# Two-column pivot completion on VectorE, with selection, gap and sign work placed between its links

**Profiler page.** How to read it: one execution, slowest core, us unless ns; L and a number is a source line. 1 busy time by engine, 2 the same in 40 slices (tenths; PEclk the granted TensorE clock), 3 DMA queues, 4 the chain that set the end, 5 groups by cost and what they waited for, 6 DMA issues and landing times.

```text
span 643.3 us, 11505 instructions; the slowest of 8 cores (640.2 to 643.3 us)
## 1 busy us (share of the span) xinstructions
PE 415.3 (65%) x2336; PEld 323.3 (50%) x2336; DVE 557.2 (87%) x3566; ACT 323.5 (50%) x1060; POOL 227.2 (35%) x713
## 2 busy tenths in 40 slices
PE   1888877776666554443278581760136999999993
PEld 1666655555444332221167571640034788888861
DVE  2888899999999999999898999999964889999982
ACT  0455454555555555554387571130003677778873
POOL 6444444444444444333334320000001144444443
PEclk9999999999999999999995576555556999999996
DMA  6900000000000000000000000000000001110112
GB/s 92 220 6 1 2 2 1 2 2 2 1 3 1 2 1 2 2 1 2 1 1 2 2 1 0 2 1 1 0 1 1 1 1 32 32 25 23 31 48 61
DMA packets 7110, 9.74 MB, mean 15 GB/s; under 512 B 2317, under 2 KB 2949, under 8 KB 7039
## 3 DMA queue, kind: packets, MB, share of 16 engines
q1 hardware_dynamic: 7039, 9.01, 6.2%
HBM read 5.07 MB, written 3.93 MB: 14 GB/s over the span
## 4 chain that ended last, share of the span: by engine, by line
DVE 42%; PE 27%; POOL 13%; issue 9%; ACT 7%; POOLq 0%; ACTq 0%; DVEq 0%
DVE inv_pivots L555 7%; DVE Qt L559 5%; PE bank L1194 5%; PE bank L1233 5%; POOL A L951 4%; ACT urow_outer L1024 4%; PE bank L1199 4%; DVE refl L383 4%; PE bank L1200 3%; PE bank L1201 3%; POOL mcol L948 3%; POOL refl L955 2%; DVE piv L640 2%; DVE reflect_cols L383 2%; DVE inv_piv L636 2%
## 5 line engine op out<-in xcount | busy, mean ns | idle before, releaser
L1045 ACT ACTIVATE refl<-refl,scale_back 118x1 f32<-118x1 f32 (+58 forms) x118 | 34.7, 294 | 86.1 <-DVE scale_back L477 86.1
L1211 PE MATMUL bank<-ident,mcol 118*118 118x118 f32 (+58 forms) x118 | 38.6, 327 | 47.6 <-POOL mcol L948 46.1
L1233 PE MATMUL bank<-ident,refl 119*119 119x119 f32 (+58 forms) x118 | 38.9, 330 | 46.2 <-POOL refl L955 45.9
L948 POOL TENSOR_SCALAR mcol<-refl 118x1 f32<-118x1 f32 (+58 forms) x118 | 33.6, 284 | 94.5 <-DVE reflect_cols L440 52.8
L555 DVE RECIPROCAL inv_pivots<-Qt 120x14 f32<-120x14 f32 x354 | 60.7, 213 | 0.3
L951 POOL TENSOR_TENSOR A<-A,urow_outer 118x118 f32<-118x118 f32 (+58 forms) x118 | 36.0, 305 | 57.1 <-ACT urow_outer L1024 57.1
L559 DVE TENSOR_TENSOR Qt<-Dl,inv_pivots 120x14 f32<-120x14 f32 x354 | 49.0, 174 | 0.0
L1194 PE MATMUL bank<-refl,reflect_cols 119*119 119x2 f32 (+58 forms) x236 | 42.8, 250 | 7.0 <-DVE reflect_cols L383 2.2
L1024 ACT ACTIVATE urow_outer<-bank,mcol 118x118 f32<-118x118 f32 (+58 forms) x118 | 36.1, 306 | 21.2 <-POOL mcol L948 19.0
L1211 PEld LDWEIGHTS bank<-ident,mcol 118*118 118x118 f32 (+58 forms) x118 | 17.5, 148 | 57.7 <-POOL mcol L948 57.0
L1233 PEld LDWEIGHTS bank<-ident,refl 119*119 119x119 f32 (+58 forms) x118 | 17.7, 150 | 56.3 <-POOL refl L955 56.2
(11 more groups left out here) (421 smaller groups left out, 1519.1 us busy)
## 6 DMA issues: line engine op xcount, KB each, us to landing
x_all<-in_x_dram SPq DMA_DIRECT2D x4, 960.0 KB, 17.8
out_dram<-o SPq DMA_DIRECT2D x16, 240.0 KB, 2.4
w_s<-in_L_gnn_W_dram SPq DMA_DIRECT2D x2, 256.0 KB
b_s<-in_L_gnn_b_dram SPq DMA_DIRECT2D x1, 240.0 KB
wo_s<-in_L_gnn_wo_w_dram SPq DMA_DIRECT2D x1, 60.0 KB
gwb<-in_L_gnn_g_w_dram SPq DMA_DIRECT2D x1, 60.0 KB
phb<-in_L_gnn_ph_w_dram SPq DMA_DIRECT2D x1, 60.0 KB
thb<-in_L_gnn_th_w_dram SPq DMA_DIRECT2D x1, 60.0 KB
```

Of the source, the lines that this page charges most:

```text
L948: pool.tensor_scalar(mcol[0:n, :], refl[0:n, GAP_COL, n - 1:n], -0.5, refl[0:n, D_COL, n - 1:n], ALU.mult, ALU.subtract).then_inc(nm_ready, 1)
L1045: act.activation(refl[0:r, U_BESIDE, r - 1:r], refl[0:r, U_HAT, r - 1:r], ACT.Copy, scale=scale_back[0:r, k + 1:k + 2]).then_inc(beside_re ...
L1211: te.transpose(bank[7][0:n, 0:n], mcol[0:n, :].broadcast_to([n, n]), ident[0:n, 0:n]).then_inc(mrow_done, 1)
L1233: te.transpose(bank[3][0:n, 0:n], refl[0:n, A_COLUMN, n - 2:n - 1].broadcast_to([n, n]), ident[0:n, 0:n]).then_inc(old_diagonal_done, 1)
```

**Old kernel.**

- time, median of 3 runs: 645.88 us (645.63 to 646.29)
- the profiled execution's own time: 645.03 us
- its span on the slowest core (core 4): 643.3 us
- spans of the eight cores: 640.2 to 643.3 us
- VectorE (DVE) busy: 557.2 us, 87%
- TensorE (PE) busy: 415.3 us, 65%
- granted TensorE clock, mean of core 4: 0.881
- granted TensorE clock, 426.4 to 490 us: 0.50
- the stretch of the change, first pivot to the batch loop's first VectorE operation: 426.4 to 483.8 us
- VectorE busy in 426.4 to 451.0 us: 24.57 of 24.60 us

**Reference program.**

```python
# x: (128, 120, 512), adj: (120, 120) symmetric, float32
degv = A.sum(0) + A.sum(1) - diagonal(A)
dinv = degv ** -0.5
Ln = dinv[:, None] * (diag(degv) - A) * dinv[None, :]
_, U = eigh(Ln)                                   # 120 eigenvectors
h = relu(layernorm(x))
out = relu(einsum('vn,bvd->bnd', U, h) @ W1 + b1) @ W2 + b2
# g, theta, phi: 1x1 convolutions of out, max-pooled by 2 for g and phi
y = softmax(theta @ phi) @ g
z = batchnorm(conv(y)) + out
x = x + einsum('nv,bvd->bnd', U, z) + z
x = x + einsum('bnf,nm->bmf', relu(layernorm(x)), adj * adj) + l1_bias
```

**Patch.** The two scalar chains of the pivot completion become one chain of operations on both columns. Between its reciprocal and its subtraction, and between the subtraction and the next reciprocal, one operation each is placed: the selection from `Qt` in 30 pairs of pieces, the reciprocals of the selected pivots, parts of `q_piv`, the near flags, the widened gaps and their reciprocals, and the first sign rows. Near gaps are now widened by 2^100, so that their reciprocal needs no mask. The first half of the sign rows goes between the operations that form `z` and `tz`; the sign tree is written with fewer operations. `turned` waits for each of its two products by itself and does the halved product first. The eigenvalue row and the sign row come from a transpose of a broadcast column in place of a product with a diagonal matrix.

```diff
+    BIG = 2.0 ** 100
...
-            there = [here(), here()]
+            def pick(first_row, end_row):
+                rows = Qt[:, first_row:end_row, :, :].rearrange(every)
+                step(dve.tensor_tensor(rows, rows, choice[:, :].unsqueeze(1).broadcast_to([N, 2 * (end_row - first_row), F]), op=ALU.min))
+                mark['picked'] = here()
+
+            def keep_pick(first_row, end_row):
+                dve.wait_ge(dve_steps, mark['picked'])
+                step(dve.tensor_reduce(piv[:, first_row:end_row, :].rearrange("p i s -> p (i s)"),
+                                       Qt[:, first_row:end_row, :, :].rearrange(every), AX.X, ALU.max))
+                mark['picks_kept'] = here()
+
+            def invert_picks(first_row, end_row):
+                dve.wait_ge(dve_steps, mark['picks_kept'])
+                step(dve.reciprocal(inv_piv[:, first_row:end_row, :], piv[:, first_row:end_row, :]))
+
+            def flag_near(first, end):
+                dve.wait_ge(gap_ready, 3)
+                step(dve.tensor_scalar(near[:, first:end], far[:, first:end], NEAR * NEAR, BIG, ALU.is_le, ALU.mult))
+                mark['flagged'] = here()
+
+            def widen_near(first, end):
+                dve.wait_ge(dve_steps, mark['flagged'])
+                step(dve.tensor_tensor(gapinv[:, first:end], gap[:, first:end], near[:, first:end], op=ALU.add))
+                mark['widened'] = here()
+
+            def invert_gap(first, end):
+                dve.wait_ge(dve_steps, mark['widened'])
+                step(dve.reciprocal(gapinv[:, first:end], gapinv[:, first:end]))
+
+            def halve_near(first, end):
+                step(dve.tensor_scalar(nearhalf[:, first:end], near[:, first:end], 0.5 / BIG, None, ALU.mult))
+
+            def scale_diagonal(first, end):
+                step(dve.tensor_tensor(q_piv[:, first:end, :], dlv[:, first:end, :], inv_unit[:, first:end, :], op=ALU.mult))
+
+            def t7(r):
+                return cut_rows[:, r, 0:7]
+
+            lo_, hi_ = slice(LEAF - 1, 7 * LEAF, LEAF), slice(LEAF, 7 * LEAF + 1, LEAF)
+
+            def beside_reciprocal(t):
+                if t < 30:
+                    pick(2 * t, min(2 * t + 2, HALF - 1))
+                elif t < 45:
+                    invert_picks(4 * (t - 30), min(4 * (t - 30) + 4, HALF - 1))
+                elif t < 51:
+                    scale_diagonal(20 * (t - 45), 20 * (t - 45) + 20)
+                elif t == 51:
+                    step(dve.tensor_scalar(t7(1), Eb[:, lo_], 0.0, 2.0, ALU.is_ge, ALU.mult))
+                elif t == 53:
+                    step(dve.tensor_scalar(t7(1), t7(1), 1.0, None, ALU.subtract))
+                elif t == 55:
+                    step(dve.tensor_tensor(t7(2), t7(1), Eb[:, lo_], op=ALU.mult))
+
+            def beside_pivot(t):
+                if t < 30:
+                    keep_pick(2 * t, min(2 * t + 2, HALF - 1))
+                elif t < 33:
+                    flag_near(40 * (t - 30), 40 * (t - 30) + 40)
+                elif t < 36:
+                    widen_near(40 * (t - 33), 40 * (t - 33) + 40)
+                elif t < 51:
+                    invert_gap(8 * (t - 36), 8 * (t - 36) + 8)
+                elif t < 54:
+                    halve_near(40 * (t - 51), 40 * (t - 51) + 40)
+
+            last_pivot = here()
             for i in range(HALF, N):
-                for s in range(2):
-                    dve.wait_ge(dve_steps, there[s])
-                    step(dve.reciprocal(inv_piv[:, i - 1, s:s + 1], piv[:, i - 1, s:s + 1]))
-                    there[s] = here()
-                for s in range(2):
-                    dve.wait_ge(dve_steps, there[s])
-                    step(dve.tensor_tensor(piv[:, i, s:s + 1], late[:, i - HALF, s:s + 1], inv_piv[:, i - 1, s:s + 1], op=ALU.subtract))
-                    there[s] = here()
-            first = Qt[:, 0:HALF - 1, :, :].rearrange(every)
-            step(dve.tensor_tensor(first, first, choice[:, :].unsqueeze(1).broadcast_to([N, N - 2, F]), op=ALU.min))
+                dve.wait_ge(dve_steps, last_pivot)
+                step(dve.reciprocal(inv_piv[:, i - 1, :], piv[:, i - 1, :]))
+                inverted = here()
+                beside_reciprocal(i - HALF)
+                dve.wait_ge(dve_steps, inverted)
+                step(dve.tensor_tensor(piv[:, i, :], late[:, i - HALF, :], inv_piv[:, i - 1, :], op=ALU.subtract))
+                last_pivot = here()
+                beside_pivot(i - HALF)
             settle()
-            link(dve.tensor_reduce(piv[:, 0:HALF - 1, :].rearrange("p i s -> p (i s)"), first, AX.X, ALU.max))
-            link(dve.reciprocal(inv_piv[:, 0:HALF - 1, :], piv[:, 0:HALF - 1, :]))
 
 
             last_ = slice(0, N - 1)
             link(dve.tensor_scalar(kept_inv[:, last_, :], inv_piv[:, last_, :], PIVOT_CAP, -PIVOT_CAP, ALU.min, ALU.max))
-            step(dve.tensor_tensor(q_piv[:, :, :], dlv[:, :, :], inv_unit[:, :, :], op=ALU.mult))
             step(dve.tensor_scalar(cap_back[:, last_, :], kept_inv[:, last_, :], PIVOT_CAP, 1.0 / PIVOT_CAP, ALU.is_ge, ALU.mult))
...
+            step(dve.tensor_tensor(t7(4), q_piv[:, lo_, 0], t7(2), op=ALU.subtract))
+            dve.wait_ge(dve_steps, summed)
+            step(dve.tensor_tensor(z_up[:, :], z_up[:, :], dlv[:, :, 0], op=ALU.subtract))
+            middle_left = here()
+            step(dve.tensor_tensor(t7(5), q_piv[:, lo_, 1][:, ::-1], t7(2), op=ALU.subtract))
+            dve.wait_ge(dve_steps, middle_left)
+            step(stt(z_down[:, :], z_up[:, :], -1.0, z_up[:, :], ALU.mult, ALU.max))
+            magnitude = here()
+            step(dve.reciprocal(t7(4), t7(4)))
+            dve.wait_ge(dve_steps, magnitude)
+            step(dve.tensor_reduce(col(SMALLEST), z_down[:, :], AX.X, ALU.min))
...
+            whole = here()
+            dve.wait_ge(dve_steps, raised)
+            step(dve.tensor_tensor(t7(4), t7(4), t7(2), op=ALU.mult))
+            dve.wait_ge(dve_steps, whole)
             ttr(scratch[:, :], z[:, :], z[:, :], col(Z_SQUARED)).then_inc(pow_in, 1)
+            dve.wait_ge(pow_in, 3)
+
+            mass, spare = cut_rows[:, 0, 0:8], cut_rows[:, 11, 0:4]
+            quarters, halves = cut_rows[:, 8, 0:4], cut_rows[:, 9, 0:2]
+            link(dve.tensor_reduce(mass, scratch[:, :].rearrange("p (a b) -> p a b", b=LEAF), AX.X, ALU.add))
+            step(dve.tensor_reduce(quarters, mass.rearrange("p (a b) -> p a b", b=2), AX.X, ALU.add))
+            quartered = here()
             dve.wait_ge(powed, 3)
-            link(dve.tensor_scalar(z[:, :], z[:, :], col(Z_INV_NORM), None, ALU.mult))
+            step(dve.tensor_scalar(z[:, :], z[:, :], col(Z_INV_NORM), None, ALU.mult))
             mark['z'] = here()
+            dve.wait_ge(dve_steps, quartered)
+            step(dve.tensor_reduce(halves, quarters.rearrange("p (a b) -> p a b", b=2), AX.X, ALU.add))
+            dve.wait_ge(dve_steps, mark['z'])
 
             step(dve.tensor_tensor(tz[:, :], z[:, :], DD[:, :, 0], op=ALU.mult))
             step(dve.tensor_tensor(tzx[:, 0, 0:N - 1], z[:, 1:N], Eb[:, 0:N - 1], op=ALU.mult))
             step(dve.tensor_tensor(tzx[:, 1, 0:N - 1], z[:, 0:N - 1], Eb[:, 0:N - 1], op=ALU.mult))
             settle()
-            link(dve.tensor_tensor(tz[:, 0:N - 1], tz[:, 0:N - 1], tzx[:, 0, 0:N - 1], op=ALU.add))
-            link(dve.tensor_tensor(tz[:, 1:N], tz[:, 1:N], tzx[:, 1, 0:N - 1], op=ALU.add))
+            step(dve.tensor_tensor(tz[:, 0:N - 1], tz[:, 0:N - 1], tzx[:, 0, 0:N - 1], op=ALU.add))
+            upper_added = here()
+            step(dve.tensor_tensor(t7(3), t7(1), z[:, hi_], op=ALU.mult))
+            signed_sum = here()
+            dve.wait_ge(dve_steps, upper_added)
+            step(dve.tensor_tensor(tz[:, 1:N], tz[:, 1:N], tzx[:, 1, 0:N - 1], op=ALU.add))
             mark['tz'] = here()
-
-            dve.wait_ge(gap_ready, 4)
-            link(dve.tensor_scalar(near[:, :], far[:, :], NEAR * NEAR, None, ALU.is_le))
-            step(dve.tensor_tensor(gapinv[:, :], gap[:, :], near[:, :], op=ALU.add))
-            step(dve.tensor_scalar(nearhalf[:, :], near[:, :], 0.5, None, ALU.mult))
-            step(dve.tensor_scalar(far[:, :], near[:, :], -1.0, 1.0, ALU.mult, ALU.add))
-            settle()
-            link(dve.reciprocal(gapinv[:, :], gapinv[:, :]))
-            link(dve.tensor_tensor(gapinv[:, :], gapinv[:, :], far[:, :], op=ALU.mult))
-            link(dve.tensor_tensor(scratch[:, :], z[:, :], z[:, :], op=ALU.mult))
-
-            mass = cut_rows[:, 0, 0:8]
-            step(dve.tensor_reduce(mass, scratch[:, :].rearrange("p (a b) -> p a b", b=LEAF), AX.X, ALU.add))
...
-            def turned(kept):
-                dve.wait_ge(turn_done, kept)
-                step(dve.tensor_tensor(turn[:, :], bank[2][0:N, 0:N], lamrow[:, :], op=ALU.mult))
-                step(dve.tensor_tensor(scratch[:, :], bank[2][0:N, 0:N], nearhalf[:, :], op=ALU.mult))
-                settle()
```

(157 more changed lines are left out.)

**Estimate beforehand.** VectorE alone was taken to bound the kernel from first pivot to second correction; +2.6 for slots, -4.7 and -0.3 behind the chain, -3.2 and -3.6 in the corrections gave -9.2 us, so 636.7 us, range 634.6 to 639.5.

**Effect.** New time over old: 0.9836, so faster.

The changed kernel takes 635.09 us, median (634.96 to 635.53), against 645.75 us (645.28 to 646.29) for the kernel before on the same chip: a ratio of 0.9836, 95% interval 0.9819 to 0.9853, or 10.7 us less.

What follows compares the result with a forecast made beforehand.

Steps and rivals of the forecast that it cites:

- VectorE alone bounds this part, and the rest only starts earlier: From first pivot to second correction VectorE is busy and TensorE waits; what leaves its chain leaves the end.
- A link of the chain: Pivot chain: each link is about 0.20 us of latency, so a two-column chain keeps pace and leaves slots.
- The filled slots cost 2.6 us: Pivot chain: work placed between its links was to lengthen it by 2.6 us in all.
- A piece of the selection: Pivot chain slots: selecting 56 elements was to cost about 0.06 us beyond the slot.
- The wait of each maximum for its selection: Pivot chain slots: each maximum must wait for its selection, 0.08 us a step for 30 steps.
- The small reciprocals of 6 to 8 elements: Pivot chain, the remaining steps: small reciprocals in the slots were to cost perhaps 0.02 us.
- The first subtraction moves to its product's end, -3.0 us, and the new order gives 0.2: First correction: subtraction starts near 466.5 us instead of 469.52, -3.0 us; one operation leaves the way, -0.2 us.
- The tree in about twelve links, then three wide operations, 3.0 us in all, so -3.4 us: Second correction: VectorE work before the subtraction shrinks from 6.4 us to 3.0 us, twelve links of 0.20 us included.
- The sign operations between those on `z` fit the gaps: 0: Forming `z`: small sign operations placed between its operations fit the latency gaps and add 0 us.
- The way to a slower kernel: Pivot chain: about 110 filled slots each hold the next link 0.2 us, +22 us, 656 us; chance of slower 0.04.

**Why the prediction was right, and which terms were off.**

**The main cause.** The kernel lost 10.7 us because VectorE work that stood on the path to `U`, while the products behind it waited, was moved into the times in which VectorE only waited for a result of its own, or was left out. Three blocks make up 9.8 us of it. First, selection, maximum and reciprocal of the early pivots, 4.7 us as whole operations behind the pivot chain, went into the gaps of the chain, which grew by 1.7 us; with the two-column chain and this work (and the scaling of the diagonal) in its gaps, and nothing else changed, the kernel before took 642.2 us in place of 645.8. Second, gap and sign work left the interval from the scaling of `z` to the first correction's subtraction, which fell from 6.43 to 3.28 us. Third, the sign tree shrank and was partly moved ahead, so that the interval from the first product behind the first correction to the second correction's subtraction fell from 6.38 to 2.73 us. With the sign work put back as and where it was, but for its first three rows, the changed kernel took 639.0 us, 3.9 us more. No run puts the gap work back alone; its 2.1 us are read from the rows (464.74 to 466.83 us in the kernel before). Nor does a run part what the tree gained by being shorter from what it gained by moving.

**VectorE alone bounds this part, and the rest only starts earlier: right.** The batch loop's first VectorE operation moved from 483.84 to 473.13 us, 10.7 us, and the median time by as much. One wait on another engine was passed over: before the scaling of `z`, VectorE waits for a power computed on GpSimd. It cost no error, as from the sum of squares to the scaling there are 0.96 us before and 0.95 us after.

**A link of the chain (an operation that needs the one just before it) is waiting, so one two-column chain runs at the same pace and leaves a gap, a slot, after each link: right.** With empty slots the chain took 24.54 us against 24.50, and the 6.45 us of work that was then done behind it cost 1.67 us when put into the slots. With that work behind the chain the kernel took 639.7 us in place of 635.1.

**The filled slots cost 2.6 us: mis-sized, 1.7 us.** This is the largest miss, 0.9 of the 1.5 us by which the sum was short. Its parts as written do not give 2.6: 30 x 0.08 and 30 x 0.02 us are 3.0 us, and 30 x 0.06 us for the pieces of the selection would make 4.8. Each part was too high, and one cost was not seen:

- A piece of the selection was to cost 0.06 us beyond its slot; it cost nothing, as the subtraction behind it starts 0.20 us after the reciprocal with it and without it.
- The wait of each maximum for its selection was put at 0.08 us a step. It is 0.034 us (0.43 against 0.396), 1.0 us over 30 steps: the maximum starts 0.23 us after its selection, and for most of that the chain would have waited anyway. With each maximum one step later the steps were 0.39 us and the kernel took 634.6 us.
- The small reciprocals of 6 to 8 elements were given 0.02 us a step and cost almost nothing; those steps took 0.396 us, those of the chain before 0.392.
- GpSimd stops the chain near 434 us, for 1.0 us before and 1.5 us after, so that the 0.41 us a step read from the whole chain was 0.39 us of steps and a pause, and 0.5 us of the 1.7 us are the pause grown longer. With GpSimd's work moved away the chain took 24.8 us and the kernel 633.7 us.

So the 2.6 us came as near as they did partly by luck: what the slots themselves cost, 1.2 us, was put more than twice too high, and the longer pause made up for 0.5 us of that.

**The first subtraction moves to its product's end, -3.0 us, and the new order gives 0.2: right, -3.2 and -0.2.** It starts 0.04 us after the product's end. What moved it was mostly the gap work and the first three sign rows, 2.5 us: with the other sign rows put back it came only 0.6 us later.

**The tree in about twelve links, then three wide operations, 3.0 us in all, so -3.4 us: right, -3.7 us.** The tree's twelve operations took 463.70 to 466.00 us, 2.3 us in place of 2.4, and the three wide ones 0.19 us each, 0.57 us. Another 0.1 us is that the tree's first operation no longer waits for the correction's last one and starts 0.14 us ahead of the product, in place of 0.02.

**The sign operations between those on `z` fit the gaps: 0: right.** The stage from the caps to the scaling of `z` is 0.4 us shorter, 0.3 of it the scaling of the diagonal, which went into the chain's slots. The largest such operation, a reciprocal of 7, starts 0.20 us after its neighbour and the next link starts at 0.31 us, as it did before.

**The way to a slower kernel**, an operation in a slot that holds the next link until it has left the pipeline: it did not happen. The subtraction starts 0.20 us after the reciprocal with or without a selection of 56 elements between them, though that selection takes 0.20 us and starts 0.08 us into the slot.

**What to carry to other kernels.**

In a chain of small dependent operations on one engine, measure start to start with the slot empty and with it filled. Here a link took 0.20 us, and one independent operation of up to 56 elements, or a reciprocal of 8, in its slot cost almost nothing, as long as it did not itself depend on the operation just ahead of it. The share of busy time does not show such slots: in the chain of the kernel before VectorE counts as busy for 24.57 of 24.60 us. Before cutting VectorE work, see which product ends last before each operation that reads it; once the first correction's subtraction followed its product by 0.04 us, nothing more was to be had there by removing VectorE work ahead of it, by these rows. A mean step read over a long chain can hide a pause: compare a few steps with the mean.

**What the runs showed of the hardware.**

VectorE's pivot chain pauses near 434 us, which was not expected. VectorE in the changed kernel, core 6, two steps that take 2.34 us in place of 0.86:

```profile
433.21 0.16 DVE L700 RECIPROCAL inv_piv<-piv 120x2 f32<-120x2 f32 x1
...
433.94 0.16 DVE L700 RECIPROCAL inv_piv<-piv 120x2 f32<-120x2 f32 x1
434.01 1.16 DVE L633 TENSOR_TENSOR Qt<-Qt,choice 120x56 f32<-120x56 f32 x1
435.10 0.41 DVE L704 TENSOR_TENSOR piv<-Db,inv_piv 120x2 f32<-120x2 f32 x1
435.43 0.20 DVE L638 TENSOR_REDUCE piv<-Qt 120x4 f32<-120x56 f32 x1
435.55 0.15 DVE L700 RECIPROCAL inv_piv<-piv 120x2 f32<-120x2 f32 x1
```

GpSimd, core 6, in the same stretch:

```profile
433.83 1.26 POOL L1067 TENSOR_TENSOR w2L<-w_s,w2H 128x512 fp32r<-128x512 f32 x1
435.06 0.44 POOL L1067 TENSOR_TENSOR mixWL<-mixW,mixWH 121x120 fp32r<-121x120 f32 x1
```

The selection at 434.01 us, two inputs in SBUF, takes 1.16 us in place of 0.20 and ends at 435.17, as GpSimd's subtraction ends at 435.09; the subtraction at 435.10 takes 0.41 in place of 0.16 and ends at 435.51, as GpSimd's next one ends at 435.50. The maxima and reciprocals, with one input, keep their 0.20 and 0.16 us beside GpSimd's work. With GpSimd's four subtractions behind the second correction, the same selection took 0.20 us. All eight cores of the changed kernel show these two long steps, and none does once the subtractions are moved. In the kernel before it was the one-column subtractions that were caught; core 4, a pair that ends at 435.30 us, as GpSimd's subtraction there ends at 435.21, and takes 1.06 us in place of 0.23:

```profile
434.24 1.06 DVE L640 TENSOR_TENSOR piv<-Db,inv_piv 120x1 f32<-120x1 f32 x2
```

The Trainium skill, SBUF — State Buffer, section "Who interferes with whom", says that a VectorE instruction with two SBUF inputs contends with a GpSimd instruction that reads SBUF, that the ports they share are an exclusive lock, and that the order of issue decides who blocks. These rows agree: where GpSimd came first VectorE took 1.16 us in place of 0.20, and its one-input operations are spared (0.20 us for a maximum, 0.16 us for a reciprocal). GpSimd itself was not held up: its subtraction for `w2` takes 1.26 us beside the chain and 1.26 us where it was moved to.

A selection of 56 elements occupies VectorE for at most 426.53 - 426.41 = 0.12 us, as the subtraction behind it starts when it is due. The maximum of 56 does hold the next reciprocal: it starts 426.77 - 426.64 = 0.13 us after the maximum and 0.24 us after the subtraction it needs, in place of 0.20. The Trainium skill, Vector Engine (DVE) Microarchitecture Reference, section "5.2 Measured stream behaviour on trn2", gives about 75 ns an instruction and 1.04 ns a column, which by our estimate is 0.133 us for 56 columns; the maximum agrees with its 0.13 us, and the selection is a little faster with 0.12.
